# Reordering the last loop, the routing plan and the first weight splits of a two-layer mixture-of-experts kernel

**Trace summary.** How to read it: one execution, slowest core, us unless ns; L and a number is a source line. 1 busy time by engine, 2 the same in 40 slices (tenths; PEclk the granted TensorE clock), 3 DMA queues, 4 the chain that set the end, 5 groups by cost and what they waited for, 6 DMA issues and landing times.

```text
span 1062.9 us, 17633 instructions
## 1 busy us (share of the span) xinstructions
PE 910.1 (86%) x5022; PEld 777.6 (73%) x5023; DVE 480.5 (45%) x1351; ACT 351.8 (33%) x927; POOL 440.5 (41%) x392
## 2 busy tenths in 40 slices
PE   5878888877896799999979999999887578688887
PEld 5778888865675677777757777777677577577776
DVE  6733345345565433233213233232378855444555
ACT  3344444331221233333323433433343122123321
POOL 4523244459684440449699930000077722000011
PEclk9989899868998899999989999999898669899999
DMA  6667698877895546548667434334389875545551
GB/s 160 168 174 180 194 284 256 262 241 242 275 323 151 139 101 176 158 102 238 184 179 224 143 107 110 99 115 128 105 239 304 276 220 141 138 125 145 139 149 68
DMA packets 125921, 190.39 MB, mean 179 GB/s; under 512 B 19760, under 2 KB 68912, under 8 KB 125488
## 3 DMA queue, kind: packets, MB, share of 16 engines
q1 hardware_dynamic: 78672, 85.27, 30.7%
q0 software_dynamic: 21216, 70.57, 22.0%
q10 hardware_dynamic: 25984, 33.96, 9.1%
HBM read 108.92 MB, written 59.83 MB: 159 GB/s over the span
## 4 chain that ended last, share of the span: by engine, by line
PE 54%; DVE 9%; DMA 5%; SPq 5%; POOL 3%; issue 2%; ACT 2%; ACTq 1%; DVEq 0%; POOLq 0%
PE bank L712 45%; SPq L402 4%; PE bank L1207 4%; DMA xrow<-x_rows 3%; DVE csum L1765 2%; PE bank L1225 2%; POOL pack L1927 1%; PE bank L722 1%; DVE A L661 1%; PE bank L832 1%; DMA gath<-tile_y,yslot 1%; POOL gath L2037 1%; DMA x_rows<-csum 1%; DMA csum<-token_y 1%; POOL pack L1924 1%
## 5 line engine op out<-in xcount | busy, mean ns | idle before, releaser
L712 PE MATMUL bank<-pack,xT 128*128 (+1 forms) x1344 | 374.5, 420 | 38.2 <-DVE yo L1833 18.1
L712 PEld LDWEIGHTS bank<-pack,xT 128*128 128x128 f32 x1344 | 249.6, 197 | 87.6 <-DVE yo L1833 18.9
L712 PE MATMUL bank<-pack,zT 128*128 (+1 forms) x576 | 155.8, 407 | 21.4 <-DVE zT L1698 21.4
L712 PE MATMUL bank<-xin,composite 128*128 128x256 f32 x960 | 137.8, 307 | 15.0 <-DMA composite<-kernels 14.8
L712 PEld LDWEIGHTS bank<-pack,zT 128*128 128x128 f32 x576 | 107.5, 192 | 54.1 <-DVE zT L1698 22.7
L1693 DVE TENSOR_TENSOR xT<-bank,xT 128x512 fp32r<-128x512 f32 x96 | 66.2, 691 | 178.3 <-ACT xT L972 178.1
L712 PEld LDWEIGHTS bank<-xin,composite 128*128 128x128 f32 x960 | 133.0, 218 | 18.0 <-DMA composite<-kernels 17.1
L722 PE MATMUL bank<-A,back_taps 128*128 128x224 f32 (+2 forms) x720 | 113.3, 316 | 27.4 <-DVE A L661 22.7
L722 PEld LDWEIGHTS bank<-A,back_taps 128*128 128x128 f32 x720 | 105.8, 209 | 31.0 <-DVE A L661 25.7
L1927 POOL TENSOR_TENSOR pack<-rawp,pack 128x1552 fp32r<-128x1552 f32 (+1 forms) x28 | 91.9, 3284 | 3.1
L1977 POOL DMA_INDIRECT sorted_x<-prow,slot x64 | 62.7, 980 | 72.0 <-DVE slot L1536 47.8
(11 more groups left out here) (295 smaller groups left out, 1129.3 us busy)
## 6 DMA issues: line engine op xcount, KB each, us to landing
tin<-sorted_x SPq DMA_DIRECT2D x80, 256.0 KB, 3.1
tile_y<-ty ACTq DMA_DIRECT2D x80, 256.0 KB, 3.6
rawp<-in_packs POOLq DMA_DIRECT2D x53, 256.0 KB, 5.4
rawp<-in_packs POOLq DMA_DIRECT2D x12, 528.0 KB, 7.3
composite<-kernels SPq DMA_DIRECT2D x72, 80.0 KB
raw<-in_packs POOLq DMA_DIRECT2D x20, 256.0 KB, 5.8
composite<-kernels1a SPq DMA_DIRECT2D x64, 80.0 KB, 2.8
composite<-kernels1b SPq DMA_DIRECT2D x64, 80.0 KB, 2.1
```

Source lines behind the costliest of these rows:

```text
L712: mm = pe.matmul(dst, lhs(p), rhs(q), start=start and k == 0, stop=stop and k == n - 1)
```

**Old kernel.**

| what | value |
|---|---|
| measured, median of 3 | 1068.74 us |
| profiled execution, its time and its span | 1064.72 us, 1062.9 us |
| PE (matmul) busy | 910.1 us, 86% |
| DVE busy | 480.5 us, 45% |
| ACT busy | 351.8 us, 33% |
| POOL busy | 440.5 us, 41% |
| mean granted TensorE clock | 0.924 |
| DVE sums `csum` (L1765), share of the chain that ended last | 2% |
| DMA of layer-1 rows, `xrow<-x_rows`, share of that chain | 3% |
| SyncE issues of kernel placements (L402), share of that chain | 4% |
| PE idle before L712 matmuls, ended by DVE `yo` (L1833) | 18.1 us |

**Reference program.**

```python
# x: (64, 32, 512); both layers add their result to their input
x = x + L0_ffn(L0_cond(x, style))
x = x + L1_ffn(L1_cond(x, style))

# cond: four modulated convolutions in a row, kernel size 3 ('same', 'upsample', 'same', 'downsample'),
#       weight = SCALE * w * s[sample]; weight *= rsqrt(sum(weight**2) + EPS)
# L0_ffn: 2048 tokens of 512, 16 experts of 256, the best 4 for each token, and one shared expert
scores = sigmoid(x @ gate_w.T) + bias
topk_w, topk_idx = top_k(scores, 4);  topk_w /= sum(topk_w) + 1e-20
out = sum over chosen e of cw[e] * ((silu(x @ Wg[e].T) * (x @ Wu[e].T)) @ Wd[e].T)
out += (silu(x @ Sg.T) * (x @ Su.T)) @ Sd.T
# L1_ffn: a base product, and low-rank products of 8 experts, the best 2 for each token
result = x @ W_base.T + b_base
probs = softmax(x @ W_gate.T);  top_p, top_i = top_k(probs, 2);  top_p /= sum(top_p)
out = result + sum over r, e of (x @ A[e].T * route_w[e]) @ B[e].T
```

**Patch.**

- First stage: the packages 1 and 2 (the second and third) are split there in quarter pieces, as package 0 was; the split of package 3 goes behind the wait for the routing tables.
- Shared tiles: their loop is written out. The sum with x is one step later on VectorE, and the plan takes four gaps where it had six. The first `a3_low` of layer 1 goes behind the routed tiles.
- Third stage: 9 sums where there were 14; the other seven are made in the last loop's first four passes.
- Last loop: on SyncE the loads of rows come one pass ahead and last in a pass; GpSimd places the odd kernels; on VectorE the first `x_low` for the next pass comes behind the `result` steps and `likeliest`, where it stood ahead of them; on TensorE the second base product comes behind the second `apply`.

```diff
-        BUILD_SUMS = {-1: (0,), 0: (1,), 1: (2,), 2: (3,), 3: (4, 5), 4: (6, 7), 5: (8, 9), 6: (10, 11), 7: (12, 13)}
-        EARLY_SUMS = 14
+        EARLY_SUMS = 9
-        SUMS = {0: (14,), 1: (15,)}
+        SUMS = {0: (9, 10), 1: (11, 12), 2: (13, 14), 3: (15,)}
...
@@ SyncE @@
                 if g < 2:
                     load_x1(g)
-                    place_kernel(sp, 1, g)
+                if g == 0:
+                    place_kernel(sp, 1, 0)
+            for g in range(2, 4):
+                load_x1(g)
             for i in range(NB + 2):
-                for u in range(2):
-                    if 2 * i + 2 + u < NG:
-                        load_x1(2 * i + 2 + u)
                 if i + 1 < NB:
                     place_kernel(sp, 1, 2 * i + 2)
...
                 for g in SUMS.get(i, ()):
                     summed(g)
-                if i + 1 < NB:
-                    place_kernel(sp, 1, 2 * i + 3)
+                for u in range(2):
+                    if 2 * i + 4 + u < NG:
+                        load_x1(2 * i + 4 + u)
...
@@ ScalarE @@
+            def shared_tiles():
...
-                    own_rows(h, 1)
+                    rows(h, 1)
...
+                act.wait_ge(s_scales, 2)
+                a3_high(act, NB)
+                rows(h, 1)
                 save(h, 1, dst, 2 * n - 1)
-            tiles(0, NG // 2, ytok, with_x=True)
-            act.wait_ge(s_scales, 2)
-            a3_high(act, NB)
+            shared_tiles()
             tiles(NG // 2, TILES // 2, ys)
...
+                if i > 0:
+                    exponents(i - 1)
                 if i + 1 < NB:
                     x_high(act, 1, 2 * i + 2)
-                if i > 0:
-                    exponents(i - 1)
...
@@ TensorE @@
             def last_ranks():
-                pe.wait_ge(s_ty, CREDIT + 2)
-                ranks(NB - 1, LAST + 1)
+                ranks(NB - 1, 3, (I0, I0 + E0))
...
                 if i > 0:
+                    if i in ENDS:
+                        pe.wait_ge(s_xtl[1], 2 * i)
+                        ends_sums(pe, ENDS[i], 0)
                     low_rank(i - 1)
                     if i in ENDS:
-                        ends_sums(pe, ENDS[i], 0)
+                        ends_sums(pe, ENDS[i], 1)
                     base_products(2 * i - 2)
-                    if i in ENDS:
-                        ends_sums(pe, ENDS[i], 1)
-                    base_products(2 * i - 1)
                     if i in ENDS:
                         ends_sums(pe, ENDS[i], 2)
                 if i < NB:
-                    apply(pe, 1, 2 * i + 1, (lambda: ends_sums(pe, ENDS[i], 3)) if i in ENDS else None)
+                    apply(pe, 1, 2 * i + 1)
+                if i in ENDS:
+                    ends_sums(pe, ENDS[i], 3)
+                if i > 0:
+                    base_products(2 * i - 1)
...
@@ VectorE @@
+            def shared_tiles(between):
+
+                n = NG // 2
+                xt_low(0, 0)
+                xt_low(0, 1)
+                last_choose()
+                gated(0, 0)
+                for h in range(n):
+                    if h + 1 < n:
+                        xt_low(h + 1, 0)
+                    if h > 0:
+                        rows_and_x(h - 1, 1)
+                    zt_low(h, 0)
+                    gated(h, 1)
+                    if h + 1 < n:
+                        xt_low(h + 1, 1)
+                    rows_and_x(h, 0)
+                    zt_low(h, 1)
+                    if h + 1 < n:
+                        gated(h + 1, 0)
+                    for part in between.get(h, ()):
+                        part()
+                rows_and_x(n - 1, 1)
...
-            tiles(0, NG // 2, last_choose,
-                  (lambda: last_place(LAST + 1), plan_padding, plan_starts, plan_packages, plan_rows, plan_table),
-                  rows_and_x)
+            shared_tiles({0: (lambda: last_place(3, (I0, I0 + E0)),), 1: (plan_padding,), 2: (plan_starts, plan_packages),
+                          3: (plan_rows, plan_table)})
+            tiles(NG // 2, TILES // 2, (plan_results, plan_results_rows))
             a3_low(dve, NB)
-            tiles(NG // 2, TILES // 2, None, (plan_results, plan_results_rows))
...
-                for g in BUILD_SUMS.get(k, ()):
-                    combine(g)
+                if k == NB - 1:
+                    ends_evict(dve, link, 1, 3)
+                if k >= -1:
+                    combine(k + 1)
                 if k in (4, 5):
                     x_low(dve, 1, k - 4)
-                if k > 3:
+                if 3 < k < NB - 1:
                     ends_evict(dve, link, 1, k - 4)
...
-                if i + 1 < NB:
-                    x_low(dve, 1, 2 * i + 2)
...
                     likeliest()
-                    if i in ENDS:
-                        ends_evict(dve, link, ENDS[i], 2)
+                if i + 1 < NB:
+                    x_low(dve, 1, 2 * i + 2)
+                if i in ENDS:
+                    ends_evict(dve, link, ENDS[i], 2)
+                if 0 < i <= NB:
                     weigh()
...
@@ GpSimd @@
-            EARLY_PACKS, PIECES = 1, 4
+            EARLY_PACKS, PIECES = 3, 4
...
             pool.wait_ge(s_conv[0], NG)
             load_pack(4)
-            for m in range(EARLY_PACKS, 3):
-                split_pack(m)
-                load_pack((2, 5, 3)[m])
             scatters(NB - 1)
...
-            split_pack(3)
-            load_pack(6)
             pool.wait_ge(s_route, 1)
+            for m in range(EARLY_PACKS, 4):
+                split_pack(m)
+                load_pack((2, 5, 3, 6)[m])
...
-            for g in range(NG - 1):
+            for g in range(EARLY_SUMS + 2):
                 gather(g)
-            for g in range(2):
-                add_bias(g)
-            gather(NG - 1)
-            for g in range(2, NG):
-                add_bias(g)
+                if g == 3:
+                    place_kernel(pool, 1, 1)
+            for i in range(NB + 1):
+                for g in SUMS.get(i, ()):
+                    if g + 2 < NG:
+                        gather(g + 2)
+                if i > 0:
+                    for u in range(2):
+                        add_bias(2 * i - 2 + u)
+                if 2 * i + 3 < NG:
+                    place_kernel(pool, 1, 2 * i + 3)
```

More of the change, by code:

```diff
@@ L759, in back0, with apply @@
                                 lambda q: A1[:, q, u, :]) for k in range(TAPS)]).then_inc(s_p0, 1)
-        def apply(pe, c, g, between=None):
+        def apply(pe, c, g):
             u = g % 2
@@ L771, in apply @@
                                for d in range(STEPS5)])
-                if between and pair == 0:
-                    between()
             mm.then_inc(s_conv[c], 1)
@@ L997, in x_tile_of, with tiles @@
             def x_tile_of(h, u):
-                act.dma_start(x_tile[u][:, :], a["x"][ds(2 * h + u, 1), :, :].rearrange("a p l -> (a p) l"))\
+                act.dma_start(x_tile[u][:, :], a["x"][2 * h + u])\
                    .then_inc(s_xt_in[u], 16)
[L1002 to L1009, removed]
+            def shared_tiles():
+                n = NG // 2
+                act.wait_ge(s_xl[0], NG)
+                act.wait_ge(s_p2, NB)
+                for u in range(2):
+                    x_tile_of(0, u)
+                xt_high(0, 0)
+                xt_high(0, 1)
+                silu(0, 0)
+                for h in range(n):
+                    if h + 1 < n:
+                        xt_high(h + 1, 0)
+                    if h > 0:
+                        save(h - 1, 1, ytok, 2 * h - 1)
+                        x_tile_of(h, 1)
+                    zt_high(h, 0)
+                    silu(h, 1)
+                    if h + 1 < n:
+                        xt_high(h + 1, 1)
+                    zt_high(h, 1)
+                    if h + 1 < n:
+                        silu(h + 1, 0)
+                    save(h, 0, ytok, 2 * h)
+                    if h + 1 < n:
+                        x_tile_of(h + 1, 0)
+                save(n - 1, 1, ytok, 2 * n - 1)
+            def tiles(h0, n, dst):
                 xt_high(h0, 0)
@@ L1017, in tiles @@
                     silu(h, 1)
-                    own_rows(h, 0)
+                    rows(h, 0)
                     xt_high(h + 1, 1)
                     save(h, 0, dst, 2 * i)
-                    if with_x:
-                        x_tile_of(i + 1, 0)
                     zt_high(h, 1)
                     silu(h + 1, 0)
-                    own_rows(h, 1)
+                    rows(h, 1)
                     save(h, 1, dst, 2 * i + 1)
-                    if with_x:
-                        x_tile_of(i + 1, 1)
                 h = h0 + n - 1
@@ L1192, in last_ranks @@
             def last_ranks():
-                pe.wait_ge(s_ty, CREDIT + 2)
-                ranks(NB - 1, LAST + 1)
+                ranks(NB - 1, 3, (I0, I0 + E0))
             def total():
                 pe.wait_ge(s_slots, NB + 1)
```

(51 more changed lines are left out.)

**After the run.** New time over old: 0.964, so faster.

The changed kernel takes 1030.22 us, the median of 4 runs (1020.39 to 1033.0), beside 1066.8 us for the kernel before on the same chip: ratio 0.964, 95% interval 0.958 to 0.9701. The profiled execution was the fastest of the runs, 1020.39 us with a span of 1018.5 us.

A forecast was written before the change was run, and what follows sets the result against it. The prediction took TensorE to bound the kernel, with idle time in three stretches the change touches. From 1068.7 us it took 11 (shared stage, net), 22 (third stage) and 15 (last loop): about 1021 us, range 1003 to 1041.

The forecast's parts named there:

- Shared stage, -16 us: Shared stage: splitting packages 1 and 2 earlier, 3 after the plan, removes some 12 us of VectorE stretching; moving first low part, about 4.
- Returned by the first stage, +5 us: First stage: eight more quarter pieces and their loads, with DMA share already 0.78 and TensorE mostly busy, charged 5 us.
- -11 us forecast: Splits and moved low part, net of what the first stage takes back: -11 us.
- Third stage, -22 us: Stage before the last loop, paced by sums and gathers: leaving five of 14 sums lets the loop begin about 22 us sooner.
- Last loop, -15 us: Cutting the cycle of placements, row load, parts, `yo`, base products: passes from about 25 us near 20; with moved sums, -15 us.
- The way to no gain: Moved sums cost in the loop what they saved (+22), GpSimd's queue +15, first-stage stretching 11: about 1069 us; slower 0.02.
- GpSimd's in-order queue holds odd kernels: Last loop, part of the case for no gain: odd kernels wait on GpSimd behind gathers and residual adds, +15 us.

**Why the prediction was right, and which terms were mis-sized.**

**The main cause is the new order of the last loop.** With the loop's old order put back and all else of the change kept, the kernel took 1070.25 us beside 1030.22 us for the changed one, which is no gain over the kernel before (ratio 1.0019). In the old order VectorE took the next rows' low part ahead of the results of the pass before, so results, and TensorE's base products after them, waited for a row load that itself stood behind eight placements on SyncE. With the old order TensorE waited 28.4 us for those results (18.1 us in the kernel before, where the loop had fewer sums); in the changed kernel the wait is gone, and in passes 4 to 7, which carry no sums, TensorE is busy 73.28 of 73.3 us.

**The forecast of 1021 us within 1003 to 1041 us held** (1030.22 us measured; ratio 0.964, interval 0.958 to 0.9701). Its steps:

- *Shared stage, -16 us (-12 for the splits, -4 for the moved low part): right in kind and in its total.* It said that GpSimd's split subtractions stretch VectorE's small steps. The stage went from 117.8 to 103.0 us; with only the splits put back it was 117.7 us, and a step on 128x16 took 3.35 us beside a subtraction of 3.64 us, where in the changed kernel the same step takes 0.18 us. The two parts do not add up as forecast: the moved low part cut TensorE's wait behind the stage from 6.91 to 1.84 us, but with the splits put back the stage was no shorter for it. The rewritten tiles were never put back alone, so what they do stays open.
- *Returned by the first stage, +5 us: mis-sized.* The stage is the same code in eight profiles with the early splits and was 1 to 20 us longer there than in the kernel before (the first shared product at 234.7 to 253.7 us, mean 245.6, beside 233.9 before and 232.4 with only the splits put back). That is about 12 us against 14 us won, so the early splits are worth nothing that can be measured: with the splits put back the kernel took 1029.49 us. Splits, plan and shared tiles alone gave a ratio of 0.9964, some 4 us, against the -11 us forecast. This term can account for most of the 9 us by which the forecast was too low. The loss goes along with TensorE's wait for placed kernels in that stage: 14.8 us without the early splits, 18.8 and 19.9 us in the two shortest first stages with them, 26 to 28 us in the four longest. Why the placements land so much later in some profiles stays open.
- *Third stage, -22 us: right,* 99.8 to 79.8 us. It is the sums and their gathers: with fourteen sums ahead of the loop it was 99.8 us again.
- *Last loop, -15 us: right in its total (-17.4 us), wrong in its parts.* With fourteen sums in both, the new order took the loop from 205.3 to 173.6 us, 32 us; the moved sums gave 9 us of it back. The prediction gave only the difference of the two, so that it met the total is in part luck. It said that loading rows a pass ahead and placing odd kernels on GpSimd cut the cycle. With those placements back on SyncE, and with them its old sequence of placements and row loads, the kernel took 1024.32 us, no more than the changed one. What the prediction did not name cut the cycle: the results ahead of the low part on VectorE (and the exponents ahead of the high part on ScalarE). Put back alone the old order of these cost 15.6 us, together with SyncE's old sequence 23 to 28 us. The second base product ahead of the apply, which it did not name either, cost some 13 us by the timed runs, 6 us of it in the profiled loop.
- *The way to no gain, "the five moved sums cost in the loop what they saved before it": real, but only in the old loop.* There they saved 21.1 us in the third stage and cost 21.6 us in the loop. In the new loop they saved 20 us and cost 9.3 us. The gain forecast for the third stage was thus right only because the loop was changed as well, and the prediction added the two as if they were independent.
- *"GpSimd's in-order queue holds odd kernels": seen, without being the loss.* TensorE waits 14.2 us for placed kernels, in three waits, in the changed kernel's loop. In the chain of waits a placement stands right behind gather issues, six of them since 848.54 us; the row of the waits, then the end of that chain:

```profile
PE bank L712 <- DMA composite<-kernels1a: 14.2, 3, 6.8
...
855.39 0.95 POOL gath L2074
856.34 4.04 POOL composite L401 x7
860.38 7.15 DMA composite<-kernels1a
867.57 5.74 PE bank L712 x30
```

With the placements on SyncE that apply began at 868.66 us, 28.7 us after the loop's first turned rows instead of 32.0, and the wait for placed kernels fell to 4.3 us; waits for VectorE's edges (6.1 us) and low-rank rows (4.5 us) took its place, and the loop takes 183.5 us beside 182.9.

**What to carry to other kernels.**

An in-order engine that both feeds the next pass and releases the current one should do the releasing first; look for a wait on a load that stands ahead of an instruction which another engine is waiting for. Two orders that make up one cycle can cover for each other: undone one at a time they cost 0 and 15.6 us, together 23 to 28 us, so test pairs before a part is called useless. Work moved into a loop was paid in full (21.6 us in the loop for 21.1 us saved ahead of it) where it lengthened the loop's cycle, and for less than half (9.3 us for 20 us) where the cycle had been cut. And a stage that gets shorter because its disturbance was moved elsewhere has to be counted together with the place where it went: here 14 us won and about 12 us lost.

**What the runs showed of the hardware.**

A subtraction on GpSimd held up a VectorE instruction with two inputs until it ended. With the old place of the splits, the 128x16 addition that began at 249.53 us ended at 252.88 us, as the subtraction that ran from 249.22 us did (252.86 us); undisturbed it takes 0.18 us. The Trainium skill, "SBUF — State Buffer", section "SBUF: two separate sides", says that the two engines share a pair of ports under an exclusive lock, which VectorE needs for an instruction with two SBUF inputs when GpSimd's reads SBUF, and that the loser is blocked for the whole instruction; by that rule the wait is until the end of the other's instruction, and the trace agrees.

Idle time of TensorE in the loop cost twice. TensorE's timeline of the kernel before, base products behind an idle stretch of 8.43 us and behind none:

```profile
913.25 8.17 PE L712 MATMUL bank<-pack,xT 128*128 128x512 f32 x24 [8.43 <-DVE yo L1833]
...
1033.90 5.71 PE L712 MATMUL bank<-pack,xT 128*128 128x512 f32 x24
```

The same 24 matmuls took 2.46 us more, with a mean granted clock of 0.68 in the first of these stretches and 1.00 in the second, so part of the first ran at 1.2 GHz and all of the second at 2.4 GHz. Over the loop that was 11.7 of the 44 us between the old and the new order.
